# AdaLN block with causal linear attention: implied waits dropped on TensorE, and a chunk's scores moved between the two query and key products

## The chip, the cores and the metric

The kernel runs on one core of one Trainium2 chip. The metric is the device time of one execution in microseconds (us); the time given for a kernel is the median of its runs.

## The reference, cut to what matters

The input x has 8192 rows of 512 columns. An adaptive layer norm, causal linear attention with 16 heads of 32 columns, a residual, a second adaptive layer norm and a gated feed-forward network (hidden size 1536) follow each other. The change touches the attention alone:

```
q_prime = jax.nn.elu(q) + 1.0
k_prime = jax.nn.elu(k) + 1.0
kv_cumsum = jnp.cumsum(jnp.einsum('bhtd,bhte->bhtde', k_prime, v), axis=2)
context = jnp.einsum('bhtd,bhtde->bhte', q_prime, kv_cumsum)
norm = jnp.einsum('bhtd,bhtd->bht', q_prime, jnp.cumsum(k_prime, axis=2))
out = context / (norm[..., None] + EPS)
```

The kernel doesn't form the running sum for each row. It cuts the rows into chunks of 128, keeps a state (the sum of k v over all earlier chunks, with a column of ones beside v for the norm), and adds for each chunk the part from the state and the part from within the chunk through masked scores.

## The kernel before, in words

Every engine has its own program, and semaphores order them; the order on each engine is written out by hand. Phase 1 (attention) goes over NC = 64 chunks of 128 rows, `step(0)` to `step(63)`, fully unrolled; NT = 4 chunks make one of NB = 16 blocks of 512 rows (b, c = divmod(m, NT)). Phase 2 (the feed-forward network) goes over 16 blocks, most of them in a hardware loop, and isn't touched.

TensorE's step m of phase 1, in the order of before:

- `qk_product(b + 1, c, 0)` (L1043): 12 matmuls of 512 columns for 128 columns of q of the next block, into the bank ring[0];
- `turn_ctx(m - 1)` (L1139): 4 transposes of the last chunk's context rows, into bank 0;
- `qk_product(b + 1, c, 1)`: 12 matmuls for k, into ring[1];
- a wait until all four banks of scores are masked, then `v_product` (L1060): 12 matmuls for the values of chunk m + 4, into bank 1;
- `turn_k(m)` (L1069): 4 transposes, into bank 2;
- `out_product(m - 1)` (L1147): 12 matmuls, into bank 3;
- `attend(m)` (L1122): `from_state` (L1088, 4 matmuls in float32, which the trace shows as 8), `own_context` (L1100, 64 matmuls of 33 columns, shown as 128), `add_to_state` (L1112, 16 of 33 columns, shown as 32), and then `scores(m + 1)` (L1075, 16 matmuls of 128 columns on 32 rows, shown as 32), into banks 0 to 3.

Banks 0 to 3 serve both as scores of the heads of a group and as targets of `turn_ctx`, `v_product`, `turn_k` and `out_product`.

In the last block (b = 15) there are no query and key products: `turn_block0` (4 transposes for phase 2) stands in their place and `v_product` goes first. Steps 56 to 58 and 63 have no values product.

VectorE's step m (L899): `context(m - 1)` (L722: den, rden, ctx_rows), `mask_scores(m)` (L715, four operations, one for each bank), `grow_state(m)` (L745), `elu_max(.., 0)` (L702), `ctx_low(m - 1)` (L755), `elu_max(.., 1)`, statistics or the range of a piece of the weights, `values` (L709), `add_residual(m - 1)` (L760), and in the last chunk of a block `low_h` (L696) for the block after the next. ScalarE's step m (L600): `elu_exp(.., 0)` (L549), `ctx_split(m - 1)` (L567), `elu_exp(.., 1)`, `k_in(m)` (L560), and in the last chunk of a block `modulate_turned` (L534), whose last tiles the query product of the next step waits for.

Of the kernel before, what the change touches and what calls it, by code (L numbers as in the profile page):

```python
# [13 lines left out]
HG = P // HD  # L14
# [8 lines left out]
def adaln_block(nc, x, x_t, wqkv_t, b_qk, b_v, wout_t, b_out, w_ffn, c_in, wmod_t, out):  # L23
# [13 lines left out]
    KC = C // P  # L37
# [4 lines left out]
    NC = T // CH  # L42
    TB = 4 * CH
    NB = T // TB
    NT = 4
# [23 lines left out]
    with ExitStack() as ctx:  # L69
        def sem(name):  # L70
            return ctx.enter_context(nc.semaphore(name))
# [169 lines left out]
        qk_ready = sem("qk_ready")  # L241
# [3 lines left out]
        v_ready = sem("v_ready")  # L245
        scores_done = sem("scores_done")
        masked_ready = sem("masked_ready")
# [3 lines left out]
        ctx_ready = sem("ctx_ready")  # L251
# [8 lines left out]
        x1_ready = sem("x1_ready")  # L260
# [34 lines left out]
        def values_chunk(m):  # L295

            if m < NC - 2 * NT:
                return m + NT
            if m >= NC - NT - 1 and m < NC - 1:
                return m + 1  # L300
            return None
# [732 lines left out]
        def _(pe):  # L1034
# [8 lines left out]
            def qk_product(b, g, s):  # L1043

                n = 2 * KC * b + 2 * g + s
                if n >= 2:
                    pe.wait_ge(qk_ready, n - 1)
                for d in range(3 * KC):
                    k, q = d // 3, d % 3
                    if g == 0 and s == 0 and q == 0:  # L1050
                        pe.wait_ge(hl_ready, KC * b + k + 1)
                        if b == 0 and k == MID:
                            pe.wait_ge(wqkv_mid_ready, 1)
                        elif b == 0:
                            pe.wait_ge(wqkv_ready, k + (k < MID))
                    last = pe.matmul(ring[s][:, :], (wqk_h, wqk_h, wqk_l)[q][:, k, s * C + g * P:s * C + (g + 1) * P],  # L1056
                                     hs[q][:, k], start=(d == 0), stop=(d == 3 * KC - 1))
                last.then_inc(qk_done, 1)

            def v_product(m, to_bank):  # L1060

                here = slice((m % NT) * CH, (m % NT + 1) * CH)
                for d in range(3 * KC):
                    k, q = d // 3, d % 3
                    last = pe.matmul(to_bank[:, :], hs[q][:, k, here], (wv_h, wv_h, wv_l)[q][:, k],  # L1065
                                     start=(d == 0), stop=(d == 3 * KC - 1))
                last.then_inc(v_done, 1)
# [7 lines left out]
            def scores(m):  # L1075

                b, c = divmod(m, NT)
                pe.wait_ge(qk_ready, 2 * KC * (b + 1))
                here = slice(c * CH, (c + 1) * CH)
                for g in range(KC):  # L1080
                    for j in range(HG):
                        rows = slice(HD * j, HD * (j + 1))
                        last = pe.matmul(bank[j][:, g * CH:(g + 1) * CH], qk[b % 2][rows, g, 1, here],  # L1083
                                         qk[b % 2][rows, g, 0, here], start=True, stop=True)
                        if g == KC - 1:
                            last.then_inc(scores_done, 1)

            def from_state(m):  # L1088

                b, c = divmod(m, NT)  # L1090
                pe.wait_ge(masked_ready, HG * m + HG)
                if m > 0:
                    pe.wait_ge(state_ready, m)
                    pe.wait_ge(ctx_ready, m)
                for g in range(KC):
                    to = state_bank[:, own] if g == KC - 1 else ctx_bank[:, g * GV:(g + 1) * GV]
                    pe.matmul(to, qk[b % 2][:, g, 0, c * CH:(c + 1) * CH], state[:, g],  # L1097
                              start=(g in (0, KC - 1)), stop=False, skip_group_check=True)

            def own_context(m):  # L1100

                for n in range(H):
                    g, j = n // HG, n % HG
                    to, at_col = (state_bank, own.start + j * HV) if g == KC - 1 else (ctx_bank, n * HV)
                    for t in range(CH // HD):
                        rows = slice(HD * t, HD * (t + 1))
                        last = pe.matmul(to[rows, at_col:at_col + HV], masked[:, g, j, rows],  # L1107
                                         v_rows[:, m % VS, n * HV:(n + 1) * HV], start=False,
                                         stop=(n in (H - HG - 1, H - 1)), skip_group_check=True)
                last.then_inc(context_done, 1)  # L1110

            def add_to_state(m):  # L1112
                for g in range(KC):
                    for j in range(HG):
                        h = g * HG + j
                        last = pe.matmul(state_bank[HD * j:HD * (j + 1), g * HV:(g + 1) * HV],  # L1116
                                         k_rows[:, m % 2, g, HD * j:HD * (j + 1)],
                                         v_rows[:, m % VS, h * HV:(h + 1) * HV], start=False, stop=True,
                                         skip_group_check=True)
                last.then_inc(state_done, 1)  # L1120

            def attend(m):  # L1122

                pe.wait_ge(v_ready, m + 1)
                from_state(m)
                own_context(m)
                if m < NC - 1:
                    pe.wait_ge(k_rows_ready, m + 1)
                    add_to_state(m)
                    if m >= 1:  # L1130
                        pe.wait_ge(x1_ready, m)
                    later = values_chunk(m)
                    if m == 0:
                        pe.wait_ge(v_ready, NT)
                    elif later is not None and m < NC - NT:
                        pe.wait_ge(v_ready, later + 1)
                    scores(m + 1)

            def turn_ctx(chunk, to_bank):  # L1139
                pe.wait_ge(ctx_ready, chunk + 1)  # L1140
                if chunk < NC - 1:
                    pe.wait_ge(masked_ready, HG * chunk + HG + 1)
                for k in range(KC):
                    last = pe.transpose(to_bank[:, k * P:(k + 1) * P], ctx_rows[:, k * P:(k + 1) * P], ident[:])  # L1144
                last.then_inc(ctx_turned, 1)
# [31 lines left out]
            def step(m):  # L1177
                b, c = divmod(m, NT)
                has_proj, next_v = b < NB - 1, values_chunk(m)
                if m == 0:  # L1180
                    attend(0)
                if m == 1:
                    pe.wait_ge(v_ready, NT + 1)
                if has_proj:
                    qk_product(b + 1, c, 0)
                elif next_v is not None:
                    pe.wait_ge(v_ready, m + 1)
                    pe.wait_ge(qk_ready, 2 * KC * NB)
                    v_product(next_v, ring[1])
                if m >= 1:  # L1190
                    turn_ctx(m - 1, turn_ctx_bank)
                if has_proj:
                    qk_product(b + 1, c, 1)
                else:
                    turn_block0(c)
                if m == 0:
                    pe.wait_ge(qk_ready, 2 * KC + 1)
                    v_product(next_v, ring[0])
                else:
                    pe.wait_ge(masked_ready, HG * m + HG)  # L1200
                    if has_proj and next_v is not None:
                        v_product(next_v, v_bank)
                if m == NC - 1:
                    pe.wait_ge(held_ready, 1)
                    pe.wait_ge(v_ready, NC)
                    pe.matmul(ring[1][0:1, 0:1], w_held[:, 2:3], ones_row[:, 0:1], start=True, stop=True)\
                      .then_inc(count_done, 1)
                if 1 <= m < NC - 1:
                    turn_k(m)
                if m >= 1:  # L1210
                    out_product(m - 1, out_bank)
                    attend(m)

            def turn_block0(k):

                if k == 0:
                    pe.wait_ge(f_norm, NT)
                else:
                    pe.wait_ge(f_mod, k)
                for t in range(NT):  # L1220
                    last = pe.transpose(ring[0][:, t * P:(t + 1) * P], x1n[:, t, k * P:(k + 1) * P], ident[:])
                last.then_inc(f_turned, 1)

            for m in range(NC):
                step(m)
# [121 lines left out]
```

## Time and profile before

| | |
|---|---|
| median of 3 runs | 2219.45 us (2219.38 to 2220.91) |
| the profiled execution's own time | 2222.79 us |
| its span, first to last instruction | 2221.1 us |
| mean granted TensorE clock | 0.983 of 2.4 GHz |
| TensorE busy (matmul) | 2117.5 us, 95% of the span |
| VectorE, ScalarE, GpSimd busy | 1166.4, 610.1, 300.9 us |

Phase 1 takes about the first 1140 us, phase 2 the rest. PE in a row is TensorE's matmuls, PEld its weight loads, DVE VectorE, ACT ScalarE. A row of the timeline gives start, duration, engine, line, what is written from what, the shapes, how many instructions it merges, and in square brackets the idle time of the engine just before it with what ended it; "issue" there means that no wait which the profile shows was open.

### The profile page before, as it was taken

How to read it: one execution, taken by the hardware profiler on the slowest of the kernel's cores; microseconds unless marked ns; L12 is line 12 of the kernel's file. 1: busy time of each engine (PE TensorE's matmuls, PEld its weight loads, DVE VectorE, ACT ScalarE, POOL GpSimd, SP SyncE). 2: the span in 40 equal slices, each digit the busy share in tenths (PEclk: the TensorE clock that was granted, in tenths of full speed). 3: DMA queues.
4: the chain of work that ended last, by engine and by line, in shares of the span. 5: the costliest groups of instructions: out<-in, count | busy, mean ns of one | idle time of the engine just before them, and what ended most of it. 6: DMA issues, size and time to landing. Idle time of an engine off the chain costs nothing.

```text
span 2221.1 us, 48823 instructions
## 1 busy us (share of the span) xinstructions
PE 2117.5 (95%) x21230; PEld 1763.6 (79%) x21230; DVE 1166.4 (53%) x2387; ACT 610.1 (27%) x993; POOL 300.9 (14%) x283
## 2 busy tenths in 40 slices
PE   5899999999988899999889999999999999999998
PEld 4678888777777778888778888888888888888887
DVE  5666666655555556667544444344444343443443
ACT  4343332333223322333112222222222222222221
POOL 1622222221221122220100000000000000000000
PEclk9899999999999999999999999999999999999999
DMA  6332223222122123222230111100111100111100
GB/s 247 120 116 88 86 76 98 88 83 65 59 88 83 60 64 98 89 79 66 98 114 1 39 39 38 38 29 9 38 38 38 38 17 21 38 38 38 38 7 33
DMA packets 64760, 140.76 MB, mean 63 GB/s; under 512 B 8656, under 2 KB 8656, under 8 KB 62416
## 3 DMA queue, kind: packets, MB, share of 16 engines
q1 hardware_dynamic: 61984, 128.80, 17.7%
q0 software_dynamic: 2608, 9.44, 1.2%
q8 instruction: 140, 2.29, 0.4%
q14 instruction: 28, 0.23, 0.0%
HBM read 104.60 MB, written 33.62 MB: 62 GB/s over the span
## 4 chain that ended last, share of the span: by engine, by line
PE 92%; issue 3%; DVE 3%; ACT 2%; DMA 0%; DVEq 0%; SPq 0%; ACTq 0%
PE bank L1244 31%; PE bank L1056 16%; PE bank L1253 16%; PE bank L1065 8%; PE bank L1153 8%; PE bank L1083 3%; PE bank L1107 3%; PE bank L1097 2%; PE bank L1144 1%; PE bank L1232 1%; PE bank L1072 1%; PE bank L1116 1%; ACT hh L547 1%; ACT hf L546 0%; DVE products L821 0%
## 5 line engine op out<-in xcount | busy, mean ns | idle before, releaser
L974 DVE TENSOR_TENSOR hid<-bank,sil 128x512 f32<-128x512 f32 x192 | 132.8, 692 | 585.1 <-ACT sil L652 585.1
L652 ACT ACTIVATE sil<-bank 128x512 f32<-128x512 f32 x192 | 114.8, 598 | 780.0 <-PE bank L1244 780.0
L1244 PE MATMUL bank<-g_h,wg 128*128 128x512 f32 x768 | 300.3, 391 | 1.0 <-issue 1.0
L1253 PE MATMUL bank<-wd,hid_h 128*128 128x512 f32 x768 | 300.2, 391 | 0.2 <-DVE hid_l L979 0.2
L1253 PE MATMUL bank<-wd,hid_l 128*128 128x512 f32 x768 | 299.0, 389 | 0.0
L1244 PE MATMUL bank<-g_l,wg 128*128 128x512 f32 x768 | 298.9, 389 | 0.0
L1244 PE MATMUL bank<-g_l,wu 128*128 128x512 f32 x768 | 298.8, 389 | 0.0
L1244 PE MATMUL bank<-g_h,wu 128*128 128x512 f32 x768 | 298.8, 389 | 0.0
L555 ACT ACTIVATE e_part<-bank,neg_bqk_cols 128x512 f32<-128x512 f32 x128 | 88.2, 689 | 595.9 <-PE bank L1056 595.9
L1056 PE MATMUL bank<-hh,wqk_h 128*128 128x512 f32 x512 | 223.5, 437 | 15.9 <-DVE hl L700 9.4
L1056 PE MATMUL bank<-hl,wqk_h 128*128 128x512 f32 x512 | 208.9, 408 | 1.1 <-issue 1.1
L1056 PE MATMUL bank<-hh,wqk_l 128*128 128x512 f32 x512 | 208.8, 408 | 0.0
L706 DVE SCALAR_TENSOR_TENSOR qk<-bank,bqk_cols,e_part 128x512 f32<-128x512 f32 x128 | 96.1, 751 | 166.3 <-ACT e_part L558 165.9
L474 POOL TENSOR_TENSOR xres<-xres,gab_rows 128x512 f32<-128x512 f32 x64 | 84.2, 1316 | 672.6 <-DMA xres<-in_x 668.3
L718 DVE TENSOR_TENSOR masked<-bank,causal 128x512 f32<-128x512 f32 x256 | 158.7, 683 | 25.2 <-PE bank L1083 25.2
L1244 PEld LDWEIGHTS bank<-g_h,wg 128*128 128x128 f32 x768 | 144.2, 188 | 30.5 <-issue 1.0
L1253 PEld LDWEIGHTS bank<-wd,hid_h 128*128 128x128 f32 x768 | 144.2, 188 | 30.1 <-DVE hid_l L979 0.6
L1244 PEld LDWEIGHTS bank<-g_h,wu 128*128 128x128 f32 x768 | 144.2, 188 | 30.0
L1244 PEld LDWEIGHTS bank<-g_l,wu 128*128 128x128 f32 x768 | 144.1, 188 | 29.9
L1253 PEld LDWEIGHTS bank<-wd,hid_l 128*128 128x128 f32 x768 | 144.2, 188 | 29.4
L1244 PEld LDWEIGHTS bank<-g_l,wg 128*128 128x128 f32 x768 | 144.2, 188 | 29.3
L1056 PEld LDWEIGHTS bank<-hh,wqk_h 128*128 128x128 f32 x512 | 101.0, 197 | 45.4 <-DVE hl L700 11.5
(130 smaller groups left out, 3323.4 us busy)
## 6 DMA issues: line engine op xcount, KB each, us to landing
xb<-in_x SPq DMA_DIRECT2D x16, 1024.0 KB, 7.2
xres<-in_x SPq DMA_DIRECT2D x64, 256.0 KB, 2.7
x_dram<-xres SPq DMA_DIRECT2D x64, 256.0 KB, 2.3
x1b<-x_dram SPq DMA_DIRECT2D x16, 1024.0 KB, 7.2
xt<-in_x_t SPq DMA_DIRECT2D x15, 1024.0 KB, 5.6
out_x<-y SPq DMA_DIRECT2D x15, 1024.0 KB, 5.0
piece<-in_w_ffn SPq DMA_DIRECT2D x32, 288.0 KB, 3.0
mr_rows<-stats_dram SPq DMA_DIRECT2D x15, 512.0 KB, 4.6
```

The lines of the kernel that those rows point to most:

```text
L474: pool.tensor_tensor(xres[:, m % 2], xres[:, m % 2], gab_rows[:], ALU.add).then_inc(xres_ready, 1)
L555: act.activation(e_part[:, s], ring[s][:], ACT.Relu, bias=neg_bqk_cols[:, s * KC + g:s * KC + g + 1], scale=-1.0).then_inc(elu_neg, 1)
L652: act.activation(sil[:, k % 2], bank[4 + 2 * (k % 2)][:], ACT.Silu, scale=W_SCALE)\
L706: dve.scalar_tensor_tensor(out=qk[b % 2][:, g, s], in0=ring[s][:], scalar=bqk1_cols[:, s * KC + g:s * KC + g + 1], in1=e_part[:, s], op0=A ...
L718: dve.tensor_tensor(masked[:, :, j], bank[j][:, :].rearrange("p (g t) -> p g t", g=KC), causal[:].unsqueeze(1).broadcast_to((P, KC, CH)), ...
L974: dve.tensor_tensor(hid[:, k % 2], bank[5 + 2 * (k % 2)][:], sil[:, k % 2], ALU.mult)\
L1056: last = pe.matmul(ring[s][:, :], (wqk_h, wqk_h, wqk_l)[q][:, k, s * C + g * P:s * C + (g + 1) * P], hs[q][:, k], start=(d == 0), stop=(d ...
L1065: last = pe.matmul(to_bank[:, :], hs[q][:, k, here], (wv_h, wv_h, wv_l)[q][:, k], start=(d == 0), stop=(d == 3 * KC - 1))
L1083: last = pe.matmul(bank[j][:, g * CH:(g + 1) * CH], qk[b % 2][rows, g, 1, here], qk[b % 2][rows, g, 0, here], start=True, stop=True)
L1153: last = pe.matmul(to_bank[:, :], (ctx_h, ctx_l, ctx_h)[q][:, k], (wout_h, wout_h, wout_l)[q][:, k], start=(d == 0), stop=(d == 3 * KC - 1))
L1244: last = pe.matmul(bank[4 + 2 * (kf % 2) + s][:], w[:, k, kf * P:(kf + 1) * P], halves(g_hl[parity][half][:, k]), start=(k == 0 and half = ...
L1253: last = pe.matmul(bank[t][:], halves(hid_x[:, kf % 4, t * P:(t + 1) * P]), w_down[:, kf], start=(kf == 0 and half == 0), stop=(kf == KF - ...
```

## The change

In words: on TensorE, waits are dropped in `qk_product` (from block 1 on), `scores` (but for the first chunk), `from_state`, `attend` and `turn_ctx`; `scores(m)` leaves the end of `attend(m - 1)` and stands in step m between `qk_product(b + 1, c, 0)` and `qk_product(b + 1, c, 1)`, and the transposes of the context follow behind the second product. The wait for the residual's reader of bank 3 moves with the scores. No other engine's program changes.

```diff
--- before.py
+++ after.py
@@ -1043,7 +1043,7 @@
             def qk_product(b, g, s):
 
                 n = 2 * KC * b + 2 * g + s
-                if n >= 2:
+                if b == 0 and n >= 2:
                     pe.wait_ge(qk_ready, n - 1)
                 for d in range(3 * KC):
                     k, q = d // 3, d % 3
@@ -1075,7 +1075,8 @@
             def scores(m):
 
                 b, c = divmod(m, NT)
-                pe.wait_ge(qk_ready, 2 * KC * (b + 1))
+                if m == 0:
+                    pe.wait_ge(qk_ready, 2 * KC)
                 here = slice(c * CH, (c + 1) * CH)
                 for g in range(KC):
                     for j in range(HG):
@@ -1088,10 +1089,10 @@
             def from_state(m):
 
                 b, c = divmod(m, NT)
-                pe.wait_ge(masked_ready, HG * m + HG)
-                if m > 0:
+                if m == 0:
+                    pe.wait_ge(masked_ready, HG)
+                else:
                     pe.wait_ge(state_ready, m)
-                    pe.wait_ge(ctx_ready, m)
                 for g in range(KC):
                     to = state_bank[:, own] if g == KC - 1 else ctx_bank[:, g * GV:(g + 1) * GV]
                     pe.matmul(to, qk[b % 2][:, g, 0, c * CH:(c + 1) * CH], state[:, g],
@@ -1121,25 +1122,22 @@
 
             def attend(m):
 
-                pe.wait_ge(v_ready, m + 1)
+                b = m // NT
+                if m == 0:
+                    pe.wait_ge(v_ready, NT)
+                elif b == NB - 1:
+                    pe.wait_ge(v_ready, m + 1)
                 from_state(m)
                 own_context(m)
                 if m < NC - 1:
                     pe.wait_ge(k_rows_ready, m + 1)
                     add_to_state(m)
-                    if m >= 1:
-                        pe.wait_ge(x1_ready, m)
-                    later = values_chunk(m)
-                    if m == 0:
-                        pe.wait_ge(v_ready, NT)
-                    elif later is not None and m < NC - NT:
-                        pe.wait_ge(v_ready, later + 1)
-                    scores(m + 1)
 
             def turn_ctx(chunk, to_bank):
-                pe.wait_ge(ctx_ready, chunk + 1)
                 if chunk < NC - 1:
                     pe.wait_ge(masked_ready, HG * chunk + HG + 1)
+                else:
+                    pe.wait_ge(ctx_ready, NC)
                 for k in range(KC):
                     last = pe.transpose(to_bank[:, k * P:(k + 1) * P], ctx_rows[:, k * P:(k + 1) * P], ident[:])
                 last.then_inc(ctx_turned, 1)
@@ -1187,11 +1185,17 @@
                     pe.wait_ge(v_ready, m + 1)
                     pe.wait_ge(qk_ready, 2 * KC * NB)
                     v_product(next_v, ring[1])
+                if m >= 2:
+                    pe.wait_ge(x1_ready, m - 1)
+                if m >= 1:
+                    scores(m)
+                if m >= 1 and has_proj:
+                    qk_product(b + 1, c, 1)
                 if m >= 1:
                     turn_ctx(m - 1, turn_ctx_bank)
-                if has_proj:
+                if m == 0:
                     qk_product(b + 1, c, 1)
-                else:
+                elif not has_proj:
                     turn_block0(c)
                 if m == 0:
                     pe.wait_ge(qk_ready, 2 * KC + 1)
```

## Rows read from the trace of the kernel before

**Rows 1.** The page, part 1: busy time, share and instructions of TensorE

```profile
PE 2117.5 (95%) x21230; PEld 1763.6 (79%) x21230; DVE 1166.4 (53%) x2387; ACT 610.1 (27%) x993; POOL 300.9 (14%) x283
```

**Rows 2.** Windows: stretch, length, busy by engine (instructions), granted clock, DMA share, GB/s

```profile
172.30:359.50 187.20, 187.20 (x3075) 158.17 (x3073) 124.45 (x280) 61.67 (x96) 49.33 (x46) 1.00 0.28 88
359.50:861.50 502.00, 458.40 (x7171) 383.42 (x7169) 290.73 (x652) 143.85 (x224) 116.08 (x106) 0.97 0.24 76
861.50:1017.50 156.00, 156.00 (x2563) 131.84 (x2562) 101.58 (x230) 48.56 (x76) 44.51 (x39) 1.00 0.26 79
1017.50:1130.20 112.70, 98.36 (x1922) 82.67 (x1920) 74.32 (x176) 28.73 (x45) 11.06 (x10) 0.97 0.24 78
```

**Rows 3.** Waits of TensorE: us in total, times, longest

```profile
PE bank L1083 <- issue: 33.0, 18, 4.3
PE bank L1116 <- issue: 18.1, 12, 2.6
...
PE bank L1153 <- DVE ctx_l L757: 3.6, 5, 1.6
```

**Rows 4.** Timeline of TensorE, one step of the quiet stretch

```profile
911.19 1.06 PE L1097 MATMUL bank<-state,qk 128*128 128x132 f32 x8
912.18 1.28 PE L1107 MATMUL bank<-v_rows,masked 128*32 128x33 f32 x127
...
913.29 0.46 PE L1116 MATMUL bank<-v_rows,k_rows 128*32 128x33 f32 x31
913.68 1.17 PE L1083 MATMUL bank<-qk 32*128 32x128 f32 x32
914.78 0.50 PE L1056 MATMUL bank<-hh,wqk_h 128*128 128x512 f32 x1
...
917.64 0.60 PE L1144 MATMUL bank<-ident,ctx_rows 128*128 128x128 f32 x4
918.00 0.48 PE L1056 MATMUL bank<-hh,wqk_h 128*128 128x512 f32 x1
...
920.85 0.39 PE L1065 MATMUL bank<-wv_h,hh 128*128 128x512 f32 x1
...
923.58 0.60 PE L1072 MATMUL bank<-ident,qk 128*128 128x128 f32 x4
```

**Rows 5.** Timeline of TensorE: six of the rows behind an idle time by issue

```profile
69.62 0.34 PE L1116 MATMUL bank<-v_rows,k_rows 128*32 128x33 f32 x17 [0.65 <-issue]
...
383.20 0.39 PE L1056 MATMUL bank<-hh,wqk_h 128*128 128x512 f32 x1 [0.52 <-issue]
...
503.26 0.71 PE L1083 MATMUL bank<-qk 32*128 32x128 f32 x12 [1.61 <-issue]
...
522.58 0.72 PE L1083 MATMUL bank<-qk 32*128 32x128 f32 x14 [1.69 <-issue]
...
765.40 0.27 PE L1116 MATMUL bank<-v_rows,k_rows 128*32 128x33 f32 x9 [2.29 <-issue]
...
850.94 0.38 PE L1116 MATMUL bank<-v_rows,k_rows 128*32 128x33 f32 x20 [0.59 <-issue]
```

**Rows 6.** DMA queues in 172.3 to 359.5 us: packets, MB, share

```profile
q8 instruction: 24, 0.39, 0.9%
```

**Rows 7.** Timeline of VectorE and ScalarE in the step of rows 4

```profile
915.26 2.48 DVE L718 TENSOR_TENSOR masked<-bank,causal 128x512 f32<-128x512 f32 x4
917.65 1.20 DVE L751 TENSOR_TENSOR state<-bank,state 32x132 f32<-32x132 f32 x4
...
919.90 0.68 DVE L757 TENSOR_TENSOR ctx_l<-bank,ctx_h 128x512 fp32r<-128x512 f32 x1
```

**Rows 8.** Timeline, last chunk of a block: key transposes and the last low half

```profile
604.47 0.60 PE L1072 MATMUL bank<-ident,qk 128*128 128x128 f32 x4
...
611.45 0.69 DVE L700 TENSOR_TENSOR hl<-hf,hh 128x512 fp32r<-128x512 f32 x1 [0.72 <-ACT hh L547]
```

**Rows 9.** Timeline of TensorE: idle times near the start and in the last blocks

```profile
147.97 1.08 PE L1144 MATMUL bank<-ident,ctx_rows 128*128 128x128 f32 x4 [4.91 <-DVE masked L718]
...
1097.56 1.67 PE L1083 MATMUL bank<-qk 32*128 32x128 f32 x24 [4.27 <-issue]
...
1119.03 0.50 PE L1153 MATMUL bank<-wout_h,ctx_h 128*128 128x512 f32 x1 [0.54 <-DVE ctx_l L757]
```

## The prediction, on record before the result

> **What bounds the kernel now.** The page comes first: TensorE is busy 95% of the span [rows 1]. Phase 2 has no waits worth naming, so I ask where phase 1 loses time. Cut into windows at the first output matmul of a step, it falls into a quiet stretch of 12 steps (187.2 / 12 = 15.60 us each), a disturbed one of 28 steps (502.0 / 28 = 17.93 us), a quiet one of 10 (15.60 us again) and the last 8 [rows 2]. The matmuls per step are the same (3075 / 12 and 7171 / 28 are both 256). So the disturbed stretch holds 502.0 - 28 x 15.60 = 65.2 us that are no work, and the granted clock is 0.97 there against 1.00.
>
> The waits of TensorE name no other engine for it: 33.0 us before the scores and 18.1 us before the state update, both "issue" [rows 3]. The timeline shows the pattern [rows 5]: one idle time per step, of 0.5 to 2.6 us, always inside or just behind the fast run of small matmuls. It creeps: 12 matmuls before the end of the scores at 503.26, 14 one step later, and 14 steps after the first at 9 + 32 = 41. That is 29 matmuls or 58 instructions in 14 steps, 4.1 per step. The instruction queue brings 24 packets of 16 KB in 12 quiet steps [rows 6], two per step. I read it so: TensorE's instructions come in blocks of 256 (0.39 MB / 24 is 16 KB, 64 bytes each); a step has 512 instructions with a row, and waits of their own beside them, so the block boundary creeps against the step. Two consecutive boundaries lie half a step apart; where the instructions of about one block are all small matmuls, TensorE eats them faster than the next block arrives. The run from `from_state` to `scores` starts at 911.19 and ends before 914.78 [rows 4]: 400 instructions in 3.6 us, 256 of them (own context) in 1.1 us.
>
> The waits in the code agree with the creep: `turn_ctx` stacks two (one instruction extra), `attend` with `from_state` four (two extra), `scores` three (one extra), the first query product of a block two: 4.25 per step.
>
 I count from the stall at 69.62 [rows 5], 16 to 17 matmuls before the end of the state update of step 0, in code that the change leaves alone: a boundary lies 32 instructions before that end. Then come two products (48) and the values product (24): 104 to the start of step 1. Step 1 has 513 (one stacked wait for the output weights). Step 2 starts 617 behind the boundary, and boundaries fall 768 - 617 = 151 and 407 instructions into it and every later step. In the new order a step is: query product 0 to 23, scores 24 to 87, key product 88 to 111, context transposes to 119, values to 143, key transposes to 151, output to 175, from-state to 191, own context 192 to 447, state update 448 to 511. So one boundary is at the end of the key transposes, the other 215 instructions into the own context.
>
> Does that stall? In the kernel of before the disturbed steps begin with a boundary at the first product behind the scores (383.20) and end with one 12 matmuls into the state update (850.94, x20 of 32) [rows 5], 280 to 386 instructions behind the start of own context; in the quiet steps behind 861.5 it was at less than 280. The new place 215 lies in the quiet part, some 65 instructions from its edge, and the scores no longer lengthen the run. The other boundary has a whole own context and three products in the 300 instructions ahead of it. Both are quiet: I take all 65.2 us, the low clock behind the idle times included. Bounds: 65 and half of it.
>
> *The dropped waits themselves* cost nothing in a quiet step: transposes follow 0.23 us behind a product's last matmul whether two waits stand there or none. Price 0.
>
> *Moved scores.* Before, from the last state matmul to the last values matmul: 0.13 to the scores (913.68), 1.10 to the first query matmul (914.78), 2.63 for the product, 0.23 to the transposes (917.64), 0.36, 2.62, 0.23, 2.50: 9.80 us [rows 4]. After: g + 2.63 + 0.23 + 1.10 + 2.63 + 0.23 + 0.36 + 2.62 = g + 9.80, where g is the step from a 33-column matmul to a 512-column one. No row has it; nearest are 0.13 (33 columns to the scores) and 0.20 (scores to a product). I take 0.17: 54 steps x 0.17 = +9.2 us, bounds 7 and 11.
>
> *Who is late next.* VectorE. Set 0 at the last state matmul (913.55: the group of rows 4 less its last matmul). Scores end at about 4.2 instead of 1.3, so the four masks, 2.48 us before with 0.60 between starts [rows 7], end at 6.7. The values product needs all four, and TensorE gets there at 0.2 + 2.63 + 0.23 + 1.10 + 2.63 + 0.23 + 0.36 = 7.4: slack 0.65. The low half of the context comes behind the transposes (7.6), ScalarE's copy (8.4), and VectorE's state update (1.20 us) and elu: about 9.2 [rows 7]; the output product wants it at 10.6. Slack 1.4. In the last chunk of a block the last low half ends 611.45 + 0.69 - 604.47 = 7.7 us behind the first key transpose [rows 8]; the tenth matmul of the next query product, which needs it, came 8.9 behind before (key transposes 923.58, next query product 15.60 behind 914.78, its tenth matmul 2.13 later) and comes at 7.9 now. Slack 0.2: +1 us over 13 blocks, bounds 0 and 4.
>
> *The last 8 steps.* Without the values product (56 to 58) the low context is late: out at 9.25 instead of 7.7, about 1.3 us worse in each. In 60 to 62 nothing lies between scores and transposes but the values product, which now goes ahead of them: masks (4.2 to 6.7), state update (to 7.8) and low half (to 8.5) lie bare. Before, the masks began at 1.7 and the same chain ended at 6.1, 0.54 us of it idle (1119.03 [rows 9]): +2.4 each. That is +11. Against it stand the issue idles of before (4.27 at 1097.56 and others of 0.85 to 1.8 [rows 9, 3]), some of which come back at new places, since these steps aren't whole blocks. Net +3.5, bounds -6 and +11.
>
> *The start.* The 4.91 us at 147.97 [rows 9] wait for VectorE, which is late with the modulation. The key product now fills 2.8 us of it, the wait for all four masks gives 1.4 back: -2, bounds -4 and 0.
>
> Sum on the profiled execution: 2222.8 - 65.2 + 9.2 + 1 + 3.5 - 2 = 2169.3. The profiled execution was 3.3 us above the median of the runs, so **2166** for the median.
>
> **The rivals.** (A) The forecast. (B) The creep stops only in part, or the place is not so quiet under a busy DMA: half of the idle stays, 2166 + 33 = 2199. For it: the idle time at 1097.56 was 4.27, so a late packet can cost more than its place suggests. Against: 22 quiet steps at 15.60, with the same DMA share (0.26 and 0.28 against 0.24) [rows 2]. (C) VectorE's masks come too late for the values product. It decides from 0.65 us of delay; each half microsecond beyond costs 54 x 0.5 = 27, so 2193. Against: no row shows VectorE bound in these steps. (D) **Slower**: a standing boundary is a lock. If my count is off by 65 to 130 instructions, every step has it at the end of the state update and stalls: 54 x 65.2 / 28 = +126 on the quiet time, 2166 + 126 = 2292, and more if all idles are like the 2.29 at 765.40 with a low clock behind. For it: the count rests on one anchor. Against: the creep of 4.1 agrees with 4.25 from the code. (E) The idle times are not the instruction queue's but belong to the small matmuls; then nothing is won, and the new order costs its 9 + 11 + 1: 2219.5 + 19 = 2238, slower too. The rows speak against it: 22 steps with the same small matmuls have none.
>
> The Trainium skill (Runtime: NRT & Kernel Launch, Instruction fetch mechanics) says that instructions come in 16 KiB blocks of 256 and that crossing a boundary is mostly hidden. The trace agrees with the first and not with the second (0.5 to 2.6 us idle at one boundary per step); by the second, E would be the case.
>
> **How the numbers follow.** A 0.76, B 0.08, C 0.05, D 0.06, E 0.04, and 0.01 between all. A alone reaches from 2166 - 15 (tail -6, start -4, g low, waits 0) to 2166 + 14; with B and C the range is 2150 to 2199, which leaves out D, E and a little. A measurement of this kernel can tell 0.2% (4.4 us) from no change. A, B and C are faster (0.89); D and E slower (0.10).
>
> **What would show it.** In the new trace: steps of 15.7 to 15.8 us from start to end of 60 steps, with no issue idle before L1083 or L1116 (line numbers of before) up to step 55; a clock of 1.00 from 170 to 1000 us; the masks starting 2.5 us later behind the state update (4.2 instead of 915.26 - 913.55 = 1.7); waits for ctx_l in steps 56 to 58 and 60 to 62. An issue idle at one fixed matmul in each step means D. One that still creeps means that waits of their own are left. A wait for masked before each values product means C.

## The result, and the profile after

The changed kernel takes 2172.1 us (median of 4 runs, 2171.1 to 2175.7) against 2220.2 us for the kernel before on the same chip. The ratio is 0.978 with a 95% interval of 0.977 to 0.980. A second set of runs, beside the experiments, gave 2173.5 against 2222.7 (0.978, 0.976 to 0.979). Forecast were 2166 us and a range of 2150 to 2199.

The page of the changed kernel, part 1, answers to [rows 1]:

```profile
PE 2106.2 (97%) x21230; PEld 1741.8 (80%) x21230; DVE 1171.9 (54%) x2387; ACT 610.1 (28%) x993; POOL 299.9 (14%) x283
```

The same matmuls, a span of 2169.3 us instead of 2221.1. The waits of TensorE answer to [rows 3]:

```profile
PE bank L1151 <- DVE ctx_l L757: 8.9, 7, 1.6
PE bank L1142 <- DVE masked L718: 5.2, 5, 1.9
...
PE bank L1117 <- issue: 2.4, 3, 1.3
PE bank L1065 <- issue: 2.1, 1, 2.1
```

(L1117 is now the state update, L1084 the scores, L1142 the context transposes, L1151 the output product, L1098 from-state, L1108 own context.) The 33.0 us of issue idle before the scores are gone, and of the 18.1 before the state update 2.4 are left. What TensorE waits for now is VectorE: the low half of the context, 3.6 us before and 8.9 now, and the masks.

Windows of the changed kernel, the steady steps 5 to 53 and then the end of phase 1 (from-state of step 55 to that of step 63), with the columns of [rows 2]:

```profile
172.70:947.50 774.80, 774.80 (x12545) 642.61 (x12544) 510.50 (x1139) 250.34 (x390) 206.32 (x186) 1.00 0.27 84
963.30:1084.00 120.70, 102.52 (x1919) 83.44 (x1918) 74.74 (x177) 26.37 (x42) 13.30 (x12) 0.96 0.25 80
```

In the first line TensorE is busy in all of 774.8 us at a granted clock of 1.00. It holds 49 steps (12545 / 256): 15.81 us each. Before, the quiet steps took 15.60 and the disturbed ones 17.93 on average. One step on TensorE answers to [rows 4]:

```profile
521.57 1.28 PE L1108 MATMUL bank<-v_rows,masked 128*32 128x33 f32 x127
...
522.68 0.46 PE L1117 MATMUL bank<-v_rows,k_rows 128*32 128x33 f32 x31
523.07 0.50 PE L1056 MATMUL bank<-hh,wqk_h 128*128 128x512 f32 x1
...
525.69 0.39 PE L1056 MATMUL bank<-hh,wqk_l 128*128 128x512 f32 x1
526.01 1.17 PE L1084 MATMUL bank<-qk 32*128 32x128 f32 x32
527.12 0.50 PE L1056 MATMUL bank<-hh,wqk_h 128*128 128x512 f32 x1
...
529.98 0.60 PE L1142 MATMUL bank<-ident,ctx_rows 128*128 128x128 f32 x4
530.33 0.49 PE L1065 MATMUL bank<-wv_h,hh 128*128 128x512 f32 x1
```

The scores start 0.32 us behind the last matmul of the query product (526.01 - 525.69), where one matmul of a product follows another at 0.23. The first query matmul comes 0.13 behind the last state matmul (523.07 against 522.68 + 0.46 - 0.20). On VectorE, same step, answering to [rows 7]:

```profile
527.20 2.48 DVE L718 TENSOR_TENSOR masked<-bank,causal 128x512 f32<-128x512 f32 x4 [0.94 <-PE bank L1084]
529.61 1.20 DVE L751 TENSOR_TENSOR state<-bank,state 32x132 f32<-32x132 f32 x4
...
531.50 0.68 DVE L757 TENSOR_TENSOR ctx_l<-bank,ctx_h 128x512 fp32r<-128x512 f32 x1
```

VectorE now waits 0.94 us for the scores, which it had not to do in the step of [rows 7], and ends the fourth mask at 529.68, 0.65 us before the values product at 530.33.

The idle times that are left, in the timeline of TensorE, answer to [rows 9]:

```profile
149.03 0.66 PE L1142 MATMUL bank<-ident,ctx_rows 128*128 128x128 f32 x4 [1.89 <-DVE masked L718]
...
150.82 0.50 PE L1065 MATMUL bank<-wv_h,hh 128*128 128x512 f32 x1 [1.13 <-DVE masked L718]
...
974.98 0.50 PE L1151 MATMUL bank<-wout_h,ctx_h 128*128 128x512 f32 x1 [1.21 <-DVE ctx_l L757]
...
1031.55 0.66 PE L1142 MATMUL bank<-ident,ctx_rows 128*128 128x128 f32 x4 [0.76 <-DVE masked L718]
...
1033.34 0.66 PE L1072 MATMUL bank<-ident,qk 128*128 128x128 f32 x4 [0.70 <-DVE masked L718]
...
1035.18 0.50 PE L1151 MATMUL bank<-wout_h,ctx_h 128*128 128x512 f32 x1 [1.18 <-DVE ctx_l L757]
...
1044.76 0.42 PE L1065 MATMUL bank<-wv_h,hl 128*128 128x512 f32 x1 [2.13 <-issue]
```

The 51.8 us between the two spans, by the from-state matmuls of steps 4, 55 and 63 (before: 159.5, 1020.4, 1135.5; after: 156.9, 963.3, 1084.0): steps 0 to 4 gain 2.6, steps 4 to 55 gain 54.5 (65.2 of idle and low clock recovered, 51 x 0.21 = 10.7 paid), steps 55 to 63 lose 5.6, phase 2 gains 0.3.

### The profile page after: what moved, and what is told of

The parts are those of the page before. It is cut to its first block, busy times and chain, and to the rows that moved or that the text cites. A ratio compares the mean times of both kernels' runs of the same rounds, so it can differ in the third digit from the quotient of the medians.

```text
span 2169.3 us, 48559 instructions
## 1 busy us (share of the span) xinstructions
PE 2106.2 (97%) x21230; PEld 1741.8 (80%) x21230; DVE 1171.9 (54%) x2387; ACT 610.1 (28%) x993; POOL 299.9 (14%) x283
## 4 chain that ended last, share of the span: by engine, by line
PE 94%; DVE 4%; ACT 1%; issue 1%; DMA 0%; DVEq 0%; SPq 0%; ACTq 0%
PE bank L1248 32%; PE bank L1056 16%; PE bank L1257 16%; PE bank L1151 8%; PE bank L1065 8%; PE bank L1108 3%; PE bank L1084 3%; PE bank L1098 3%; PE bank L1236 1%; PE bank L1072 1%; PE bank L1142 1%; DVE masked L718 1%; PE bank L1117 1%; DVE products L821 0%; ACT hh L547 0%
## 5 line engine op out<-in xcount | busy, mean ns | idle before, releaser
L1056 PE MATMUL bank<-hh,wqk_h 128*128 128x512 f32 x512 | 217.2, 424 | 15.6 <-DVE hl L700 9.2
L1056 PE MATMUL bank<-hl,wqk_h 128*128 128x512 f32 x512 | 203.1, 397 | 0.0
L1056 PE MATMUL bank<-hh,wqk_l 128*128 128x512 f32 x512 | 202.0, 395 | 0.0
L1056 PEld LDWEIGHTS bank<-hh,wqk_h 128*128 128x128 f32 x512 | 97.5, 191 | 47.5 <-DVE hl L700 10.5
```

## The experiments

The theory: what stalls TensorE is a boundary between two instruction blocks of 256 that falls among the small matmuls. The dropped waits stop the creep, and the boundary happens to stand in a quiet place; the moved scores only cost. The first rival: the scores had to leave the run of small matmuls. The second: waits, or their number, cost time themselves.

In what follows "the place" is that of the boundary, in instructions behind the start of the own context, counted in the program as in the prediction. The changed kernel has it at 215, the kernel before lets it creep.

### The waits dropped, the scores not moved

```diff
 (attend, against the changed kernel)
                     add_to_state(m)
+                    if m >= 1:
+                        pe.wait_ge(x1_ready, m)
+                    scores(m + 1)
 (step)
-                if m >= 2:
-                    pe.wait_ge(x1_ready, m - 1)
-                if m >= 1:
-                    scores(m)
...
```

The rest of step stands in the order of before: query product, context transposes, key product.

> The waits dropped as in the change, the scores left at the end of attend. Every step from 2 to 55 is 512 instructions, and by my count a block boundary stands 215 instructions into the own context in each. Block theory: the kernel before stalled with a boundary 280 to 386 instructions into the run and not at 215, so no issue idle up to step 55, steps of 15.60 us (not 15.81 as in the changed kernel, which pays 0.21 for the moved scores), some idle in steps 58 to 61 (boundaries at 287, 287, 325, 363). Time 2151 us, range 2145 to 2158: the dropped waits are the whole gain and the moved scores a loss of some 20 us. Rival (the scores had to leave the run of small matmuls for the stalls to go): stalls of 1 to 2.5 us stay in about half of the steps or in all, 2190 us or more.

Measured: 2154.1 us, ratio to the kernel before 0.970 (0.968 to 0.971). Window from step 5 to step 54:

```profile
172.70:937.40 764.70, 764.70 (x12546) 646.80 (x12546) 508.39 (x1138) 250.56 (x390) 207.26 (x187) 1.00 0.28 85
```

49 steps of 15.61 us, TensorE busy throughout, although each still ends with 400 small instructions in one run. The rival falls: the scores need not move. Its waits (here L1145 is the context transposes and L1154 the output product):

```profile
PE bank L1145 <- DVE masked L718: 6.8, 3, 4.8
PE bank L1084 <- issue: 5.9, 2, 3.9
PE bank L1154 <- DVE ctx_l L757: 3.6, 5, 1.6
...
PE bank L1117 <- issue: 2.1, 3, 1.2
```

The waits for ctx_l are back at the 3.6 us of before. Issue idles of phase 1 are left only in step 0 and in steps 58 to 61.

### The scores moved, all waits kept

The edit is the other half: in the kernel before, `scores(m)` with its three waits goes between the two products.

> The scores moved as in the change, all waits kept (4.25 instructions of waits per step). Block theory: the boundary creeps by 4 per step as before. The run of small matmuls is 64 instructions shorter, so it stalls with a boundary about 283 to 346 instructions behind the start of the own context, which by count is steps 29 to 43 or so, 15 steps instead of 28; the others take 15.81 us. Time about 2198 us, range 2188 to 2212. Rival (the move is what removed the stalls): no issue idle up to step 55, 2172 to 2176 us.

Measured: 2204.9 us, ratio 0.992 (0.991 to 0.994), inside the range and 7 us above the estimate. The issue rows of its waits, and three rows of its timeline:

```profile
PE bank L1116 <- issue: 16.7, 12, 2.5
...
PE bank L1056 <- issue: 4.4, 4, 1.8
...
PE bank L1065 <- issue: 2.0, 1, 2.0
```

```profile
677.44 0.25 PE L1116 MATMUL bank<-v_rows,k_rows 128*32 128x33 f32 x3 [2.45 <-issue]
...
695.93 0.26 PE L1116 MATMUL bank<-v_rows,k_rows 128*32 128x33 f32 x5 [2.46 <-issue]
...
787.25 0.33 PE L1116 MATMUL bank<-v_rows,k_rows 128*32 128x33 f32 x15 [0.85 <-issue]
```

The idle creeps by two matmuls per step as before. Steps 30 to 44 are longer than 15.87 us (step 30 starts at 568.0, step 45 at 833.5: 265.5 - 15 x 15.81 = 28.3 us), where 29 to 43 were expected. The shorter run halves the number of disturbed steps, 15 for 28, and no more. The rival falls here too: moving the scores doesn't remove the stalls. By itself the move still gains 16 us, because the disturbed steps it saves are worth more than its 0.21 us per step.

### The changed kernel with the boundary put elsewhere

Three kernels differ from the changed one only in instructions ahead of everything: n transposes of the identity matrix, while TensorE waits for the first rows.

```diff
             pe.wait_ge(consts_ready, 2)
+            for _ in range(82):
+                pe.transpose(ring[1][:, 0:P], ident[:], ident[:])
             pe.wait_ge(xn_ready, NT)
```

With 82 of them (163 instructions, the place at 308, in the state update):

> The changed kernel with 82 transposes of the identity matrix (into a bank that is overwritten later) while TensorE waits for the first rows. They add 163 instructions ahead of everything, so that the standing boundary falls 308 instructions behind the start of the own context instead of 215, inside the state update. Block theory: an issue idle of about 2.4 us ahead of L1117's matmuls in every step from 1 to 55, mostly at the same matmul, with the low clock behind many of them: 3.5 x 55 = 190 us more, 2364 us, range 2300 to 2410, slower than the kernel before. Rival (the idles come from something else than the place in the instruction stream): 2172 us, as the changed kernel.

Measured: 2377.9 us, ratio 1.070 (1.068 to 1.072), slower than the kernel before, 14 us above the estimate; the rival with its 2172 falls. Its waits, and two rows of its timeline:

```profile
PE bank L1117 <- issue: 136.5, 55, 3.0
```

```profile
501.33 0.27 PE L1117 MATMUL bank<-v_rows,k_rows 128*32 128x33 f32 x7 [2.54 <-issue]
...
521.44 0.27 PE L1117 MATMUL bank<-v_rows,k_rows 128*32 128x33 f32 x7 [2.49 <-issue]
```

55 idles for 55 steps, always with 6 or 7 matmuls of the state update to go, 2.48 us each. From step 1 to 55 a step takes 19.76 us (1066.8 / 54), 3.95 more than the 15.81 of the changed kernel, and I put the other 1.5 us per step down to the low clock. Between 172 and 1110 us the granted clock is 0.93 on average:

```profile
172.00:1110.00 938.00, 822.20 (x12115) 670.32 (x12115) 502.23 (x1111) 246.66 (x384) 198.37 (x180) 0.93 0.22 69
```

The trace also records the packets of the instruction queue, which shows the stall from the other side. In the 0.1 us from 519.2 on one packet of 16 KB starts, and its 60.6% of the 0.1 us of 16 engines is 0.97 us of one:

```profile
q8 instruction: 1, 0.02, 60.6%
```

It starts at 519.23 and has landed at 520.19, and the idle time that began at 518.95 ends 1.25 us later, at 521.44. So it is in every kernel: each of the 33 issue idles in phase 1 of the kernel before ends 1.2 to 1.6 us after such a packet has landed, and over all ten traces each of some 220 does so after 1.0 to 1.6 us.

With 128 (255 instructions, the place at 216), the control:

> The control: the changed kernel with 128 such transposes, 255 instructions, one less than a block. The boundary falls at 216 instead of 215. Block theory: 2172 us as the changed kernel, with up to 5 us more if the transposes outlast the first wait. Rival (more instructions at the start do harm by themselves): slower than with 82.

Measured: 2175.0 us, ratio 0.979 (0.977 to 0.980). Its steps take 15.81 us from step 4 to 55, without an issue idle. More added instructions, and no harm: it is the place that counts, modulo 256.

With 66 (131 instructions, the place at 340, ten matmuls into the query product):

> The changed kernel with 66 transposes ahead (131 instructions): the boundary stands at 340, ten matmuls into the query product behind the state update. The request for a block seems to go out some 312 instructions ahead of it and the block to be there 3.4 to 4.2 us later; these 312 take 0.9 us of own context, 0.4 of state update and ten matmuls of 0.23 here, 3.6 us. So idles of 0 to 0.6 us ahead of a matmul of L1056 in most steps and no low clock: 15.9 to 16.3 us a step, 2172 + 54 x 0.25 = 2186 us, range 2174 to 2205. Rival (a boundary anywhere near the small matmuls costs the full 2.5 us): 2350 us.

Measured: 2184.7 us, ratio 0.983 (0.981 to 0.984), against an estimate of 2186.

```profile
PE bank L1056 <- issue: 11.1, 35, 0.6
```

The steps take 16.20 us (step 4 starts at 156.4, step 54 at 966.6), 0.39 more than the undisturbed ones. That is more than the 0.25 of the estimate, and the total agrees in part by luck: from step 4 to 55 this kernel is 20.0 us behind the second trace of the changed kernel, but in the last eight steps it is 6.8 us ahead (115.6 against 122.4 us), above all because at its new place it has no issue idle there, and 1.1 ahead at the start. The mechanism (small idles ahead of L1056, no low clock) is as forecast, the size per step half again as large. The edge is soft: ten matmuls of 0.23 us behind the small ones are nearly enough for the next block to arrive.

### The waits dropped, scores not moved, the boundary put elsewhere

The same transposes ahead of drop_only. With 72 (143 instructions, the place at 328, in the scores):

> drop_only with 72 transposes ahead (143 instructions): the same waits are dropped, but the boundary stands at 328 instructions behind the start of the own context, eight instructions into the scores. Block theory: an issue idle of about 2.4 us ahead of the scores in every step, 2154 + 54 x 4.2 = 2380 us, range 2320 to 2400, slower than the kernel before: dropping the waits is worth nothing by itself, only through the place where the boundary comes to stand. Rival (the waits themselves cost time, or the creep itself is harmful): 2154 us.

Measured: 2327.8 us, ratio 1.048 (1.046 to 1.050), in the range and 52 us below the estimate.

```profile
PE bank L1084 <- issue: 112.2, 57, 2.5
```

57 idles, but of 1.97 us and not 2.4, and steps of 18.95 us (from 104.1 to 1127.2 in 54), 3.3 above the quiet ones and not 4.2. I had put in the dearest steps of the kernel before; the four in which its creeping boundary passed this place (31 to 34: 19.13, 18.42, 19.61 and 18.13 us) cost 3.2 on average. The rival falls: these are the same waits as in drop_only, and 174 us more.

With 36 (71 instructions, the place at 144, and at 216 and 254 in steps 58 to 60), for a version that beats both kernels:

> drop_only with 36 transposes of the identity matrix ahead of the first rows (71 instructions). Block theory: the standing boundary moves from 215 to 144 (and 400) instructions behind the start of the own context, both outside 280 to 386; in steps 58 to 60 it then falls at 216, 216 and 254 instead of 287, 287 and 325, so the idles of drop_only in steps 59 and 60 (0.67 and 3.92 us, the latter with 6.8 us of low clock) go, and one of about 1 to 2 us comes in step 62. Steps of 15.60 us up to 55. Time 4 to 7 us below drop_only, about 2149 us. Rival (those idles come from the big weight load that is issued there, not from the place): no change against drop_only.

Measured: 2148.7 us, ratio 0.967 (0.966 to 0.968). The changed kernel took 2173.5 beside it on the same chip.

> The changed kernel, beside the others on one chip. 2172 us; drop_only's form should be 18 to 23 us below it, by 54 x 0.21 = 11 us for the moved scores in the steady steps, some 6 us in the last eight, and the rest from start and single idles.

That is 24.8 us between the two. The 18 to 23 were for drop_only's form without the transposes, which was not run in this set; across the sets it is 18.0 below the changed kernel and 5.4 above this one. The idle of 3.92 us in step 60 of drop_only

```profile
1028.08 2.08 PE L1084 MATMUL bank<-qk 32*128 32x128 f32 x30 [3.92 <-issue]
```

is gone, though the 3 MB load of weights is still issued there. The issue rows of drop_pad36, and the row of its longest one:

```profile
PE bank L1084 <- issue: 2.0, 1, 2.0
...
PE bank L1108 <- issue: 1.1, 1, 1.1
...
PE bank L1117 <- issue: 1.0, 1, 1.0
...
PE bank L1247 <- issue: 0.9, 1, 0.9
```

```profile
1049.71 1.40 PE L1084 MATMUL bank<-qk 32*128 32x128 f32 x28 [1.98 <-issue]
```

The new idle sits in step 62, 4 of the 32 matmuls into the scores, which is the place 328 where 330 was expected. Two of about 1 us stand in steps 60 and 61, at the places 254 and 292. At 254 none was expected; that one falls into the 3 MB load, whose packets run from 1017.0 to 1027.1 us.

## Why the prediction was right, point by point

**What bounds.** Right. The 65.2 us of the disturbed stretch were a matter of the instruction blocks. Putting the boundary back among the small matmuls brings the idles back in every step (82 transposes), putting it a whole block further does nothing (128), and each idle ends 1.0 to 1.6 us after an instruction packet has landed. The upper edge of the disturbed places was read 4 too low: the row at 383.20 in [rows 5] is the fourth matmul of its product and not the first, so the boundary stands at 390 and not 386. From there to 280 in 26 steps it creeps by 4.2, nearer to the 4.25 of the code than the 4.1 of the prediction. The part "mostly hidden" of the Trainium skill (Runtime: NRT & Kernel Launch, Instruction fetch mechanics) doesn't hold for this program: hidden in steps of 15.60 us, 1.97 to 2.48 us of idle per step where the boundary stands badly. Rival E, which followed it, is out.

**Dropped waits: the boundary stands still at 215.** Right, and the whole gain. The signs named for it are there: steps of 15.81 us, no issue idle from step 1 to 57, a clock of 1.00 from 94 to 1036 us, and masks that start 4.26 us behind the last state matmul (527.20 - 522.94). drop_only gains 67 us by it alone. A wait instruction costs nothing by itself: move_only, with four or five more per step, has the same 15.81 us in its quiet steps as the changed kernel.

**Moved scores: +9.2 us.** Right in sign, too small: 0.21 us per step, not 0.17, which is 10.7 us in the 51 steps from 4 to 55 (54 would be 11.3). The term g, 0.17 by my choice, was 0.13, the lower neighbour. What I left out is that the scores start 0.32 us behind a product's last matmul and not 0.23; the two together make 0.22. drop_only has 15.61 where the changed kernel has 15.81.

**Who is late next.** Slack of the masks: 0.65 forecast, 0.65 found in the step shown (529.68 to 530.33). Rival C never decides: no wait for the masks stands in steps 4 to 58. The last low half of a block comes in time: +1 was forecast and nothing was lost.

**The last 8 steps: +3.5.** They lost 5.6. The idles for masks and low half were sized nearly right (0.76, 0.70 and 1.18 in step 60 make 2.6; forecast +2.4, and 1.21 for 1.3 in steps 56 to 58). Too hopeful was the recovery of issue idles: 2.13 us came back in step 61. It varies between executions of the same program: 4.09 us in the second trace of the changed kernel, where these steps lose 7.3.

**The start: -2.** It was -2.6, and -2.0 in the second trace; the idle of 4.91 became 1.89 + 1.13.

**The scale.** The sum gave 2169.3 for the profiled execution, which took 2171.1. To that I took off 3.3 us because the profiled execution of before stood that far above its median. That was chance and not a property of the profile: the changed kernel's profiled execution stands 1.0 below its median, and those of the eight later runs between 4.5 below and 0.9 above. More than half of the 6 us between 2166 and 2172 is this step.

**Rival D** (a locked boundary in a bad place, 2292 or more) was not what this kernel does, and the mechanism is real: 2378 and 2328 us in two kernels whose steps hold the same instructions as in their quick counterparts. The 126 us that I gave it were a mean over weak and strong idles of the creeping boundary; a standing one pays 3.3 to 4 us in each of 54 steps. (The 19 us of rival E are its 9 + 11 + 1 less the 2 of the start, which its sentence leaves out.)

## What to carry to other kernels

In unrolled code with long runs of small matmuls (here 400 instructions in 3.6 us), count instructions per step. Where an idle of "issue" creeps by a fixed number of matmuls, suspect the boundary of an instruction block, and look whether the idle ends a fixed time after a packet of the instruction queue has landed. A step that is a whole number of blocks turns the creep into a lock, for the better or the worse. Then the place is a knob of its own, set by a few dozen instructions in a stretch where the engine waits anyway, and any later edit of the program ahead of it (even one wait more) has to be counted again. And test the two parts of a change apart: here dropping the waits alone gains 67 us and moving the scores alone 16, but both together gain only 48, because with the stalls gone the move has nothing left to save and costs 18.

## What the runs showed of the hardware that was not expected

An idle time of about 2 us can be followed by the lower clock. With 82 transposes the idles are 1.9 to 3.0 us long, and the granted clock is 0.93 over 938 us. In that stretch the trace has 36 times 3.4 us at 0.50 (the level of 1.2 GHz), behind 36 of the 47 idles, so not behind all of them. The cost of the clock (1.5 us per step there, an estimate from the step time less the idle) is more than half of the idle's own. The length of the idle doesn't decide alone: in move_only three of the eight idles above 1.5 us in the steady steps had such a stretch behind them, and with 72 transposes one of 1.44 us had one (at 224.6) and one of 2.27 us had none (at 886.0). What does decide stays open.

How early the next block is asked for and how long it takes was read off the idles of the kernel before as some 312 instructions and 3.4 to 4.2 us. The packets in the traces bear it out in part. In the three kernels with a boundary standing behind the small matmuls (82, 72 and 66 transposes) the packet starts 0.6 to 1.9 us after the matmul 256 instructions back, takes about 1 us, and the idle ends 3.1 to 4.3 us after that matmul (143 idles, medians 3.8, 3.7 and 3.7). In the kernel before, whose boundary creeps towards the own context, the packet starts anywhere from 0.9 us ahead of that matmul to 1.6 us behind it. So the request isn't tied to the start of a fixed matmul, and what it is tied to stays open.

With the 3 MB load of weights beside it the wait could be longer. The packet that ends the idle of step 60 or 61, in six traces (us; its start is also given from the matmul 256 instructions back):

| trace | packets of the load | packet starts | takes | idle |
|---|---|---|---|---|
| before | 1086.6 to 1096.3 | 1095.28, after 3.67 | 0.94 | 4.27 |
| drop_only | 1019.0 to 1029.6 | 1025.70, after 3.22 | 0.89 | 3.92 |
| changed, second trace | 1033.7 to 1043.0 | 1043.27, after 3.32 | 0.88 | 4.09 |
| changed, 128 transposes | 1035.9 to 1044.8 | 1045.10, after 3.20 | 0.94 | 3.63 |
| changed | 1032.9 to 1041.5 | 1042.39, after 1.47 | 0.89 | 2.13 |
| move_only | 1061.4 to 1070.1 | 1071.89, after 1.46 | 0.93 | 1.95 |

In the last two rows the load was over before that matmul or 0.6 us behind it, and the packet started after 1.5 us. In the other four the load ran on for 2.9 us or more, and the packet started after 3.2 to 3.7. The rows "changed" and "second trace" are the same program. So with the load beside it the packet starts late, and its transfer takes the 0.9 us of the others. That fits the load as the cause; it was not tried by moving the load.
